# Fill and drain of a four-layer pipeline: earlier x loads, stack semaphores by parity, moved gate weights, two banks for the last gate blocks

**Trace summary.** How to read it: one execution, slowest core, us unless ns; L and a number is a source line. 1 busy time by engine, 2 the same in 40 slices (tenths; PEclk the granted TensorE clock), 3 DMA queues, 4 the chain that set the end, 5 groups by cost and what they waited for, 6 DMA issues and landing times.

```text
span 1883.1 us, 30984 instructions
## 1 busy us (share of the span) xinstructions
PE 1641.3 (87%) x9842; PEld 1265.3 (67%) x9843; DVE 844.4 (45%) x1940; ACT 781.8 (42%) x1581; POOL 514.8 (27%) x825
## 2 busy tenths in 40 slices
PE   5688889898729999999999936799989999999987
PEld 3456556666418888888888823577767777777765
DVE  6577777788740000000000035456555556565542
ACT  1356656666502222222222214455444444545431
POOL 2325545555340000000000024333333434332000
PEclk7899999999969999999999967899999999999999
DMA  5554445454441222121221144333222232332100
GB/s 152 164 133 134 127 125 135 127 143 134 142 148 37 84 81 86 39 81 33 86 86 33 38 112 137 94 81 77 77 77 77 77 84 76 85 88 65 32 10 13
DMA packets 130742, 169.93 MB, mean 90 GB/s; under 512 B 15024, under 2 KB 106944, under 8 KB 129856
## 3 DMA queue, kind: packets, MB, share of 16 engines
q1 hardware_dynamic: 108624, 120.51, 24.1%
q0 software_dynamic: 12208, 38.55, 6.1%
q10 hardware_dynamic: 9792, 9.44, 1.4%
HBM read 108.65 MB, written 55.59 MB: 87 GB/s over the span
## 4 chain that ended last, share of the span: by engine, by line
PE 70%; DVE 8%; issue 7%; ACT 4%; DMA 3%; POOL 2%; SPq 1%; ACTq 0%; DVEq 0%; POOLq 0%
PE ps L1045 13%; PE ps L1070 12%; PE ps L1054 7%; PE ps L1036 6%; PE ps L1145 6%; PE ps L739 6%; PE ps L858 4%; PE ps L844 4%; PE ps L834 3%; PE ps L873 2%; PE ps L893 2%; PE ps L1129 2%; DVE mx L1518 1%; DMA Qst<-qk_parts 1%; DMA oT<-oT 1%
## 5 line engine op out<-in xcount | busy, mean ns | idle before, releaser
L1518 DVE TENSOR_REDUCE mx<-ps 128x2 f32<-128x512 f32 x512 | 349.0, 689 | 193.6 <-PE ps L834 169.6
L1227 ACT ACTIVATE pr<-ps 128x512 f32<-128x512 f32 x512 | 296.0, 599 | 111.3 <-PE ps L844 100.1
L1070 PE MATMUL ps<-xnT,ew 128*128 128x256 f32 x1024 | 251.6, 390 | 42.0 <-DVE hid L1724 27.8
L1045 PE MATMUL ps<-hid,ew 128*128 128x256 f32 x1152 | 255.3, 380 | 1.3 <-ACT hid L1302 1.2
L834 PE MATMUL ps<-Kst,Qst 96*128 96x256 bf16 x1024 | 202.9, 281 | 54.2 <-DVE mx L1518 27.1
L1705 DVE TENSOR_TENSOR ey<-ps,eb 128x512 f32<-128x512 f32 x36 | 24.9, 692 | 500.8 <-PE ps L1054 500.8
L1070 PEld LDWEIGHTS ps<-xnT,ew 128*128 128x128 f32 x1024 | 186.4, 192 | 85.7 <-DVE hid L1724 39.3
L1045 PEld LDWEIGHTS ps<-hid,ew 128*128 128x128 f32 x1152 | 216.0, 190 | 30.9 <-ACT hid L1302 3.0
L844 PE MATMUL ps<-Qst,Kst 120*128 120x256 bf16 x1024 | 201.0, 278 | 28.8 <-ACT pr L1227 26.9
L844 PEld LDWEIGHTS ps<-Qst,Kst 120*128 120x128 bf16 x1024 | 89.1, 99 | 113.3 <-ACT pr L1227 40.1
L834 PEld LDWEIGHTS ps<-Kst,Qst 96*128 96x128 bf16 x1024 | 98.0, 100 | 83.8 <-DVE mx L1518 32.0
(11 more groups left out here) (234 smaller groups left out, 2212.5 us busy)
## 6 DMA issues: line engine op xcount, KB each, us to landing
qk_parts<-parts SPq DMA_DIRECT2D x64, 384.0 KB, 2.7
Kst<-qk_parts SPq DMA_DIRECT2D x64, 192.0 KB
Qst<-qk_parts SPq DMA_DIRECT2D x64, 192.0 KB
ex<-expert_in SPq DMA_DIRECT2D x37, 256.0 KB, 2.7
expert_out<-ey ACTq DMA_DIRECT2D x36, 256.0 KB, 2.1
Kst<-qk_parts SPq DMA_DIRECT2D x64, 128.0 KB
Qst<-qk_parts SPq DMA_DIRECT2D x64, 128.0 KB
ew<-in_W POOLq DMA_DIRECT2D x16, 512.0 KB, 6.8
```

The source lines that it names most:

```text
L1045: last = mm(bank(2 + m, 0), w2[:, k, m * P:m * P + P], hid[:, 0, k, :], start=k == 0, stop=k == MB - 1)
L1070: last = mm(bank(b, u), Wgu[:, k, lo:lo + P], n2T[:, k, :], start=k == 0, stop=k == KB - 1)
L1227: go(pr[:, h % 8, :, :].rearrange("p a s -> p (a s)"), bank(T_BANK + h % 2), ACT.Exp, scale=SCALE).then_inc(a.exp_done, 1)
L1518: v.reduce_max(mx[:, :, h], two(S_BANK + h % 2), axis=AX).then_inc(a.s_max, 1)
```

**Starting point.**

| | before |
|---|---|
| median of 3 runs | 1882.77 us |
| profiled execution | 1885.44 us |
| its span | 1883.1 us |
| mean granted TensorE clock | 0.956 of full |
| TensorE busy | 1641.3 us (87%) |
| VectorE busy | 844.4 us (45%) |
| ScalarE busy | 781.8 us (42%) |
| GpSimd busy | 514.8 us (27%) |
| chain that ended last: TensorE share | 70% |
| DMA moved | 169.93 MB, mean 90 GB/s |

**Task.**

```python
x = x + L0(x, cond)     # qkv, softmax(q k^T / 4) over 16 heads, coherence, out projection
x = x + L1(x, cond)     # a linear map of each row (folded into the kernel's "rot")
x = x + L2(x, cond)     # gate = softmax(xn @ wg_W + ...); top 2 of 8 experts,
                        #   each relu(relu(x W1 + b1) W2 + b2) W3 + b3, weighted by the gate
def L3(x):              # B = 16, L = 256, 16 heads, HIDDEN = 1024
    x = x + attention(rmsnorm1(x))
    n = rmsnorm2(x)
    return x + (silu(n @ gate_w.T) * (n @ hid_w.T)) @ out_w.T
```

**Patch.**

- x of batches 0 to 3 is loaded at the start (it was 0 and 1, with batch 2 and 3 loaded in the first steps of phase A).
- The semaphore of a stack exists once per parity of the batch, and the stack loads of batch 1 no longer wait for batch 0's scores. Batch 1's first half is loaded right after its parts are stored, in both phases.
- The gate and up weights (`Wgu`) go into `ew[0]`, loaded by GpSimd in two parts when expert 6 is done; they were loaded into `ew[1]` by SyncE in step 0 of phase C. What phase C keeps in the other buffer changes places with them.
- In the steps 17 and 18 of phase C, odd gate blocks use bank 7 in place of bank 6; the output rows of the last batch wait until that bank is read.
- In steps 16 to 18 of phase A the scatter of batch i-3 is issued before the inverse root of batch i-2, and SyncE reads expert 0's bounds ahead of its waits.
- In phase C the parts of batch 1 are cut by GpSimd in place of VectorE; in step 1 the three front parts of batch 2 run at heads 0, 1 and 2 in place of 3, 5 and 7, the second half's maxima at head 3 in place of 1, and GpSimd cuts both of its parts before its own maxima work.

```diff
-        self.stack_in = [s(f"stack_in{hf}") for hf in range(2)]
+        self.stack_in = [[s(f"stack_in{hf}{par}") for par in range(2)] for hf in range(2)]
...
-        Wgu = ew[1][:, 0:KB * 2 * HID].rearrange("p (k n) -> p k n", k=KB)
+        Wgu = ew[0][:, 0:KB * 2 * HID].rearrange("p (k n) -> p k n", k=KB)
...
-        kept = ew[0][:, :].rearrange("p (x a e) -> p x a e", a=TH, e=E)
+        kept = ew[1][:, :].rearrange("p (x a e) -> p x a e", a=TH, e=E)
...
+        def alone(i):
+
+            return i.j is None and i.c > B
+
+        def gu_bank(i, m):
+            return HI_BANK if alone(i) and m % 2 else LO_BANK
...
-            x_load(Run(None, 1))
+            for n in range(1, 4):
+                x_load(Run(None, n))
...
                 if w and r.past(2):
-                    sp.wait_ge(a.stack_in[1], (r.n - 1) * 96)
+                    for hf in range(2):
+                        sp.wait_ge(a.stack_in[hf][r.par], r.half * 96)
...
                 if r.past(2):
                     sp.wait_ge(a.t_made, (r.n - 2) * H + 8 * hf + 8)
-                elif r.n:
-                    sp.wait_ge(a.s_made, 8 * hf + 8)
...
+            for w in (1, 0):
+                stack(A, Run(None, 1), 0, w)
...
-                if i.has(1):
+                if i.has(1) and i.past(1):
                     for w in (1, 0):
                         stack(A, i.at(1), 0, w)
...
-                if i.has(2):
-                    if i.past(2):
-                        sp.wait_ge(A.out_made, i.n * 2 - 2)
+                if i.has(2) and i.past(2):
+                    sp.wait_ge(A.out_made, i.n * 2 - 2)
                     x_load(i.at(2))
...
-            tiles(0)
+            lo, hi = bounds(0)
+            sp.wait_ge(end0_out, 16)
+            sp.wait_ge(scattered, 16 * B * 2 * TH)
+            tiles(0, lo, hi)
...
                 if i.is_(-1):
                     for w in (1, 0):
                         parts_store(C, i.at(2), w)
-                if i.has(0) and i.has(1):
+                    for w in (1, 0):
+                        stack(C, i.at(2), 0, w)
+                if i.past(1) and i.has(1):
                     for w in (1, 0):
                         stack(C, i.at(1), 0, w)
-                if i.is_(0):
-                    sp.dma_start(Wgu, wgu.rearrange("(k p) n -> p k n", p=P)).then_inc(wgu_in, 16)
...
+                if i.has(-3) and not i.has(0):
+                    scatter(i.at(-3))
+                if i.has(-2):
+                    inverse_rms(ss, rr, sq_done, i.at(-2), rr_done, None, ssg, guard0)
+                if i.has(-3) and i.has(0):
+                    scatter(i.at(-3))
...
+            with pool.Fori(0, KB) as k:
+                used = pool.value_load(firsts[0:1, XP - 1:XP], min_val=0, max_val=TILES)
+                pool.wait_ge(ey_read, used)
+                pool.dma_start(Wgu[:, bass.ds(k, 1), :], wgu[bass.ds(k * P, P), :].rearrange("(k p) n -> p k n", p=P))\
+                    .then_inc(wgu_in, 16)
...
                 if i.has(1) and i.past(1):
                     low_parts(C, i.at(1), 1)
+                    if i.is_(1):
+                        low_parts(C, i.at(1), 0)
                 if i.has(0):
                     maxima_parts(C, i, 0)
-                if i.has(1) and i.past(1):
+                if i.has(1) and i.past(2):
                     low_parts(C, i.at(1), 0)
...
+            def front_slots(i):
+
+                return (0, 1, 2) if i.is_(1) else (3, 5, 7)
...
                     if h == 0 and i.has(-3):
-                        pe.wait_ge(act_done, (i.n - 3) * HB + 2)
-                        gate_up(i.at(-3), 3, LO_BANK)
+                        pe.wait_ge(act_done, (i.n - 3) * HB + (3 if alone(i) else 2))
+                        gate_up(i.at(-3), 3, gu_bank(i, 3))
...
                     if h in (2, 4, 6, 7) and i.has(-3):
                         m = {2: 4, 4: 5, 6: 6, 7: 7}[h]
-                        pe.wait_ge(act_done, (i.n - 3) * HB + m)
-                        gate_up(i.at(-3), m, LO_BANK)
...
+                        pe.wait_ge(act_done, (i.n - 3) * HB + m - int(alone(i)))
+                        gate_up(i.at(-3), m, gu_bank(i, m))
...
-                            pe.wait_ge(act_done, (i.n - 3) * HB + 3)
+                            pe.wait_ge(act_done, (i.n - 2) * HB)
```

More of the change, by code:

```diff
@@ L428, in load @@
                     sp.dma_start(dst[lo:hi, 8 * hf:8 * hf + 8, :].rearrange("p h t -> p (h t)"), src)\
-                      .then_inc(a.stack_in[hf], 16)
+                      .then_inc(a.stack_in[hf][r.par], 16)
                 if w:
@@ L502, in _, with bounds, tiles @@
             sp.dma_start(xs_d[bass.ds(row, SLOTS), :].rearrange("(a p) e -> p a e", p=P), zrow[:, :, :]).then_inc(end0_out, 16)
[L503 to L509, removed]
+            def bounds(e):
+                return (sp.value_load(firsts[0:1, bass.ds(e, 1)], min_val=0, max_val=TILES),
+                        sp.value_load(firsts[0:1, bass.ds(e + 1, 1)], min_val=0, max_val=TILES))
+            def tiles(e, lo, hi):
                 with sp.Fori(lo, hi) as g:
@@ L514, in tiles @@
                                  .rearrange("(a p) e -> p a e", p=P)).then_inc(ex_in, 16)
-            tiles(0)
+            lo, hi = bounds(0)
+            sp.wait_ge(end0_out, 16)
+            sp.wait_ge(scattered, 16 * B * 2 * TH)
+            tiles(0, lo, hi)
             sp.wait_ge(ends_out, 16 * (XP - 1))
             with sp.Fori(1, XP) as e:
-                tiles(e)
+                tiles(e, *bounds(e))
             total = sp.value_load(firsts[0:1, XP:XP + 1], min_val=0, max_val=TILES)
@@ L655, in phase_a, with scatter @@
                     head_rows(3)
[L656 to L659, removed]
+                def scatter(r):
                     if r.past(1):
@@ L727, in phase_c @@
                                 bass.IndirectOffsetOnAxis(ap=posc[:, col:col + 1], axis=0)).then_inc(gathered, 16)
+                if i.is_(-1):
+                    for w in (1, 0):
+                        low_parts(C, i.at(2), w)
             steps(pool, phase_c, -3, 3, 3)
@@ L829, in scores @@
                 if h % 8 == 0:
-                    pe.wait_ge(a.stack_in[h // 8], r.n * 96 + 96)
+                    pe.wait_ge(a.stack_in[h // 8][r.par], r.half * 96 + 96)
                 if h >= 2 or r.past(1):
@@ L1087, in between @@
                     if h == 0 and i.has(-3):
-                        pe.wait_ge(act_done, (i.n - 3) * HB + 2)
-                        gate_up(i.at(-3), 3, LO_BANK)
+                        pe.wait_ge(act_done, (i.n - 3) * HB + (3 if alone(i) else 2))
+                        gate_up(i.at(-3), 3, gu_bank(i, 3))
                     if h == 1 and i.has(-2):
                         weighted(C, i.at(-2), 3)
-                    if h == 1 and i.has(-1):
+                    if h == (3 if i.is_(1) else 1) and i.has(-1):
                         if i.past(3):
                             pe.wait_ge(act_done, (i.n - 3) * HB + 3)
+                        elif i.is_(1):
+                            pe.wait_ge(C.high_cut, 6)
                         else:
@@ L1099, in between @@
                         m = {2: 4, 4: 5, 6: 6, 7: 7}[h]
-                        pe.wait_ge(act_done, (i.n - 3) * HB + m)
-                        gate_up(i.at(-3), m, LO_BANK)
[L1102 to L1109, removed]
+                        pe.wait_ge(act_done, (i.n - 3) * HB + m - int(alone(i)))
+                        gate_up(i.at(-3), m, gu_bank(i, m))
+                    if h in front_slots(i) and i.has(1) and not i.is_(0):
+                        if i.is_(1) and h == 0:
+                            pe.wait_ge(C.v_cut, 1)
+                        elif h == 3:
+                            if i.has(-1):
+                                pe.wait_ge(C.m_cut, i.n * 2)
+                        front(i.at(1), front_slots(i).index(h))
                     if h == 15 and i.is_(-1):
@@ L1167, in between @@
                         pe.wait_ge(n2_done, i.n - 1)
-                        pe.wait_ge(wgu_in, 16)
+                        pe.wait_ge(wgu_in, 16 * KB)
                         gate_up(i.at(-2), 0, HI_BANK)
@@ L1340, in phase_c @@
                         probabilities(C, i.at(-1), h)
-                    if h == 1 and i.has(-1):
+                    slots = (0, 1, 2) if i.is_(1) else (3, 5, 7)
+                    if h == slots[0] and i.has(1) and not i.is_(0):
+                        normed(i.at(1))
+                    if h in slots[1:] and i.has(1) and not i.is_(0):
+                        high(C, i.at(1), int(h == slots[1]), None)
+                    if h == (3 if i.is_(1) else 1) and i.has(-1):
                         maxima_cut(C, i.at(-1), 1, HI_BANK)
[L1343 to L1346, removed]
                     if h in (0, 2, 4, 6, 7) and i.has(-3):
-                        gate_half(i.at(-3), {0: 3, 2: 4, 4: 5, 6: 6, 7: 7}[h], LO_BANK)
+                        m = {0: 3, 2: 4, 4: 5, 6: 6, 7: 7}[h]
```

(7 more changed lines are left out.)

**After the run.** Run time went down by 1.7%.

The changed kernel takes 1849.59 us (median of 4 runs, 1847.3 to 1854.87) against 1883.6 us of the kernel before (4 runs on the same chip, 1882.38 to 1887.3). The ratio is 0.9828 with a 95% interval of 0.981 to 0.9845, so 1.7% of the time is gone. The profiled executions have spans of 1883.1 and 1847.8 us, 35.3 us apart.

A forecast was written before the change was run, and what follows sets the result against it. TensorE was taken as the limit over most of the span, with gains only where pipelines fill and drain: 9 + 3 + 13 + 9 = 34 us, giving 1850 us, range 1839 to 1862.

The forecast's parts named there:

- Front of phase A: Start of phase A: loading x early removes batch 2's 11.0 us wait, added loads cost 1 to 2 us; 9 us gained.
- End of phase A: End of phase A: scatter before the inverse root no longer holds up the last placement; with earlier table reads, 3 us.
- Front of phase C: Start of phase C: TensorE's waits ahead of batch 1's and batch 2's first scores shrink; 13 us gained in all.
- The first half: Front of phase C, first wait, for batch 1's first stack: shrinks by about 8 us, though GpSimd cuts parts more slowly.
- The second half: Front of phase C, second wait, for batch 2's first stack: shrinks by about 5 us with earlier projections and cuts.
- End: Last two steps of phase C: two banks hide 11 us of gate-block idling, less one 1.3 us bank wait; 9 us.
- The named way to be slower: Both fronts: earlier loads delay first stacks and back-to-back projections stall TensorE, giving about 1892 us; chance of slower 0.03.

**Why the prediction was right in its sum, and where its terms were off.**

The forecast was 1850 us with a range of 1839 to 1862 us; measured were 1849.59 us, against 1883.6 us before. The main cause is that the pipelines fill and drain with less idle time on TensorE, while the work and the experts' stage stay as they were (521.88 and 521.68 us). The largest single part, 12.6 of the 35.3 us by which the profiled spans differ, is x of batch 2 loaded ahead of the 4 MB for the sums. The sum of the four terms was 34 us. The four places gave 31.4 us of the 35.3, and another 3.3 us came from a stretch that was not forecast. That the total came out so near is in part luck: two terms were too small by 3.6 and 5.0 us, and two too large by 7.2 and 4.0 us.

- **Front of phase A, forecast 9 us, measured 12.6 us.** The forecast was that x of batch 2, loaded at the start, would no longer wait behind the loads for the sums, and that mechanism was right. With x alone put back behind these loads a wait of 7.4 us returned and the stretch grew by 8.1 us; with only the early load of batch 1's stack put back it grew by 3.0 us. The term was too small because it took 11.0 us of idle time less 1 to 2 us for the added loads, and did not count the clock behind the wait. After the 10.95 us wait the granted clock was 0.50, and the projection took 3.75 us; without the wait it was 1.00 and 1.89 us. The start moved by 10.4 us and the clock gave 1.9 us more.

- **End of phase A, forecast 3 us, measured 8.0 us.** The forecast was that the last batch's placement (the computing of the rows that it is scattered to) would no longer wait for the second last scatter. That wait did go, and its stretch gave 3.3 us: 1.5 us of it came back when the scatter was put behind the inverse root again; the other 1.8 us go with the table reads that were put ahead of the waits, which no run tested by themselves. What was missed is a second effect of the same reordering: GpSimd issues expert 1's weights behind the scatter, so they now go out well before the last batch's small moves of the attention output (oT) and not beside them. These moves took 1.83 us in place of 5.63 us, and the step 4.7 us less. With the inverse root put back ahead of the scatter the moves took 5.83 us and the step 22.34 us in place of 18.08 us, and the kernel took 1861.05 us. That edit moves the scatter and the weights together; that it is the weights is read from the times of issue (2.5 us ahead of the moves in place of 7.8 us).

- **Front of phase C, forecast 13 us, measured 5.8 us.** The first half, 8 us for the wait ahead of batch 1's scores, was nearly right in size: they begin 6.8 us sooner after the last expert (63.4 in place of 70.2 us). The forecast gave two reasons, the order of issue behind the x2 load and the 2 MB of gate and up weights beside the landing. The first is borne out by the traces: the stack was issued 4.3 us sooner. The second is not: loading these 2 MB in their old place again left the scores at 62.9 us and the landing at 9.53 us, so that the landing's 2.5 us (9.65 in place of 12.13) have a cause that is not shown. The second half, 5 us for step 1, failed: the step from batch 1's first scores to batch 2's took 32.6 us in place of 30.5 us. The parts were stored early enough, but SyncE issues in program order, and the load of a later batch's rows (x2) ahead of the stack waits for batch 3's combination at head 10. The stores were issued by 1134.8 us, the x2 load went out at 1139.2 us, and the stack behind it. With the stack issued ahead of that load the 6.85 us wait for it went away, and the step took 27.3 us, 3.2 us less than before the change. The prediction had named this very obstacle one step earlier and did not look for it in the next.

- **End, forecast 9 us, measured 5.0 us.** Two banks for the last gate blocks were to hide ScalarE's and VectorE's work in each of the last two steps. Step 18 went as forecast (5.0 us; with a single bank for all gate blocks again it was 4.96 us longer, exactly as before). Step 17, the stretch between the last two x4 adds (the additions that end the attention of a batch), was forecast to give some 4 us and gave 0.04 us. The gates there were only just ahead of a second path: value products of batch 15, its normalisation on VectorE between two gate blocks, three issues and 1.91 us of small moves, then the output rows. With two banks the output rows waited for those moves, and they began at the same place as before.

- **The middle of phase A gave 3.3 us that was not forecast, and it is not shown to be the change's.** It took 386.0 us in the changed kernel, but 389.2 us in the kernel in which only the banks of the last gate blocks in phase C differ, as much as before the change. What makes it take one or the other was not tried.

- **The named way to be slower, by earlier loads that delay the first stacks and by three projections set back to back,** did not outweigh the gains. The first scores of phase A do begin later (38.16 in place of 36.85 us), which is the 1 to 2 us that had been counted. At the front of phase C TensorE's projections waited 2.9 and 3.1 us for two of ScalarE's results, 6.0 us in all, where they had waited 2.6 and 2.3 us; setting them close cost at most about 1 us, a small part of the lost term above.

**What to carry to other kernels.**

A stall on the chain can cost its length and a slow clock behind it (10.4 and 1.9 us here), so look at the granted clock of the stretch that follows. Before counting a gain, ask what else the same engine issues in that order: moving one instruction moves every transfer behind it, for better (the weights here) or worse (a load that waits ahead of one that need not). Where a gain comes from unblocking one path into a join, find the other path's arrival first; in step 17 the other path came in as late as the old one had, and of 4 us only 0.04 us were left.

**What the runs showed of the hardware that was not expected.**

- The last of four small moves of 16 KB landed 1.83 us after its issue when 2 MB of weights had nearly come, and 5.63 and 5.83 us after it beside them.
- Two megabytes issued within 1 us behind a stack load cost that load nothing that its landing (9.53 against 9.65 us) or its stage (157.52 against 157.58 us) shows.
- Two stages varied from kernel to kernel far more than the others where the code was the same: the middle of phase A lay at 386 or 388 to 389 us, the front of phase C between 154.7 and 160.6 us, with the same stack load landing in 9.09 to 12.13 us, while the drain after the last x4 add was 32.81 us in all six kernels with two banks.
